# An eight-layer attention and feed-forward network: linear attention with keys and queries in turn, three small layers in one stage, and reordered weight, attention and sign-network steps

**Profile.** The page is one execution under the profiler, slowest core; times in us unless marked ns, Lnnn a source line. Parts: engine busy times, 40 slices in busy tenths (PEclk is TensorE's granted clock), DMA queues, the critical chain, the costliest instruction groups (busy, mean ns, idle before and its releaser), DMA issues. The chain is left out here.

```text
span 3511.7 us, 51596 instructions
## 1 busy us (share of the span) xinstructions
PE 3156.7 (90%) x16656; PEld 2483.3 (71%) x16656; DVE 1873.4 (53%) x3153; ACT 1447.9 (41%) x4444; POOL 1122.5 (32%) x1018
## 2 busy tenths in 40 slices
PE   5999958888857779999999999977999999999978
PEld 4888734444436547888888888755788888888856
DVE  6344356776736646555555555555544444444455
ACT  2222169889832224444444444312333333333323
POOL 1232324444420223343333334324422222222114
PEclk8999979999988889999999999989999999999998
DMA  4333331000001111111111111001111111111101
GB/s 146 102 90 98 104 97 28 18 27 27 13 7 72 39 37 40 52 40 52 40 34 49 40 52 40 16 9 36 42 52 39 51 39 51 39 51 39 45 17 48
DMA packets 171151, 167.84 MB, mean 48 GB/s; under 512 B 10864, under 2 KB 142576, under 8 KB 164512
## 3 DMA queue, kind: packets, MB, share of 16 engines
q1 hardware_dynamic: 171040, 166.33, 15.7%
HBM read 127.50 MB, written 38.80 MB: 47 GB/s over the span
## 5 line engine op out<-in xcount | busy, mean ns | idle before, releaser
L836 DVE TENSOR_TENSOR X<-X,at_ps_wo 128x512 f32<-128x512 f32 x128 | 88.1, 688 | 371.8 <-PE at_ps_wo L700 371.8
L1340 DVE TENSOR_TENSOR at_q_tok<-at_ps_q,at_rr 128x512 f32<-128x512 f32 x128 | 88.2, 689 | 315.2 <-POOL at_rr L1100 315.2
L598 POOL TENSOR_TENSOR at_prob<-at_prob,at_rc 128x1024 f32<-128x1024 f32 x32 | 61.0, 1906 | 602.4 <-DVE at_rc L865 602.4
L2510 ACT ACTIVATE lin_q<-lin_ps_a,lin_qmax 128x64 f32<-128x64 f32 x1024 | 248.4, 532 | 0.0
L1247 ACT ACTIVATE at_q_tok<-at_ps_q 128x128 f32<-128x128 f32 x512 | 134.9, 278 | 243.6 <-PE at_ps_q L1143 243.6
L342 PE MATMUL kv_bank<-kv_w_hi,kv_ct_hi 128*128 128x512 f32 x512 | 208.5, 407 | 22.8 <-DVE kv_w_lo L260 22.7
L1196 PE MATMUL at_ps_wo<-at_wo_hi,at_ot_hi 128*128 128x512 f32 x512 | 212.1, 414 | 12.2 <-DVE at_ot_lo L1324 12.2
L700 PE MATMUL at_ps_wo<-at_wo_hi,at_ot_hi 128*128 128x512 f32 x512 | 213.3, 417 | 10.6 <-DVE at_ot_lo L824 10.6
L1143 PE MATMUL at_ps_q<-at_wq_hi,at_xt_hi 128*128 128x512 f32 x512 | 216.3, 423 | 6.5 <-POOL at_wq_lo L1084 3.9
L644 PE MATMUL at_ps_q<-at_xt_hi,at_wq_hi 128*128 128x512 f32 x512 | 213.8, 417 | 5.7 <-DVE at_xt_lo L884 5.7
L773 ACT CAST at_ot_hi<-at_ps_pv 128x512 fp32r<-128x512 f32 x128 | 75.1, 586 | 327.6 <-PE at_ps_pv L687 327.5
(11 more groups left out here) (336 smaller groups left out, 8562.4 us busy)
## 6 DMA issues: line engine op xcount, KB each, us to landing
at_v_raw<-v_scratch SPq DMA_DIRECT2D x256, 128.0 KB, 3.0
v_scratch<-kv_vsb SPq DMA_DIRECT2D x32, 512.0 KB, 3.6
kT_scratch<-kv_kts SPq DMA_DIRECT2D x32, 512.0 KB, 4.1
at_wq_raw<-wq_dram SPq DMA_DIRECT2D x16, 1024.0 KB, 5.0
at_k<-kT_scratch SPq DMA_DIRECT2D x64, 256.0 KB, 2.7
at_wo_raw<-wo_dram SPq DMA_DIRECT2D x16, 1024.0 KB, 5.2
lin_ctx<-ctx_dram SPq DMA_DIRECT2D x32, 256.0 KB, 4.1
kv_kts<-wkv_dram SPq DMA_DIRECT2D x4, 1024.0 KB, 5.7
```

Source lines behind the costliest of these rows:

```text
L598: nc.gpsimd.tensor_tensor(half, half, over_keys(rc[:, :]), ALU.mult).then_inc(s["prob"], 1)
L836: nc.vector.tensor_tensor(tile, tile, wo_ps[:, :], ALU.add).then_inc(s["xacc"], 1)
L1340: nc.vector.tensor_tensor(q_tok[:, t % 2, :, :], q_ps[t % 2][:, :, :], rr[:, t % 2, :].unsqueeze(2).to_broadcast([P, GROUP, HD]), ALU.mult)\
L2510: ex = nc.scalar.activation(q[:, u, i, DH0 * h:DH0 * h + DH0], queries_ps(i)[:, DH0 * h:DH0 * h + DH0], ACT.Exp, bias=qmax[:, u, i, h:h + 1])
```

**Timings so far.**

| quantity | value |
|---|---|
| time, median of 3 runs | 3517.8 us (3515.54 to 3519.45) |
| profiled execution | 3513.53 us, span 3511.7 us |
| TensorE busy, share of span | 3156.7 us, 90% |
| VectorE | 1873.4 us, 53% |
| ScalarE | 1447.9 us, 41% |
| GpSimd | 1122.5 us, 32% |
| mean granted TensorE clock | 0.956 |

**Task.**

```python
B, S, D = 32, 64, 512                       # x and ctx_4096 are (32, 64, 512)
x = x + _L0_xattn_ref(_layernorm(x), ctx_4096, ...)   # linear attention over the 64 rows, 8 heads
x = x + _L0_ffn_ref(_layernorm(x), ...)               # 8 low-rank experts (rank 16), soft routing
x = x + _L1_xattn_ref(_layernorm(x), ctx_4096, ctx_4096)  # channel heads of width 8
x = x + _L1_ffn_ref(_layernorm(x), ...)               # dense 512 x 512, weights from a 4-bit table
x = x + _L2_xattn_ref(_layernorm(x), ctx_4096, mask, ...) # softmax attention, RMS norm of q and k
x = x + _L2_ffn_ref(_layernorm(x), ...)               # three layers of +1/-1 weights, relu between
x = x + _L3_xattn_ref(_layernorm(x), ctx_4096, ...)   # softmax attention with biases
x = x + _L3_ffn_ref(_layernorm(x), ...)               # sign weights with routed scales
...
# inside _L0_xattn_ref, after q = Wq x and k, v = Wkv context
q = softmax(split_heads(q), axis=-2) * scale     # over the 64 channels of a head
k = softmax(split_heads(k), axis=-1)             # over the 512 positions
ctx = einsum('bhdn,bhen->bhde', k, v)
out = einsum('bhde,bhdn->bhen', ctx, q)          # then Wout, a bias, a norm over channels
...
# inside _L1_xattn_ref: qh softmax over 8 channels, kh softmax over positions
kvs = einsum('bnhd,bnhe->bhde', kh, vh)
out = einsum('bnhd,bhde->bnhe', qh, kvs)
```

**Change tried.**

- Linear attention: key and query logits of unit j follow each other on three PSUM banks, with a bank each for transposed keys and queries; the mixing of a tile moves into the next period and its last steps into the one after. The query maximum is subtracted by VectorE into SBUF, and one exponential of 512 columns replaces eight of 64 with a bias each. Rounded contexts and inputs get two buffers.
- First stage: the eight blocks of weights are loaded through six places instead of two, tile 0 is worked on between their roundings, and the table steps move to tiles 1 to 3, three entries per two tiles behind them. The loads of x move into its last tile.
- Experts, channel heads and table layer become one stage of six steps, unrolled, each layer a group behind the one before. All transposes share two PSUM banks. The norms are applied by ScalarE as scale and bias; the table product is three products of rounded halves instead of one in full float32.
- RMS attention: the norm of the first four tiles is applied before the statistics of the next.
- Sign network: order of passes layer 1 of a group, layer 0 of the next, layer 2 of the group, over six PSUM banks; weights of layers 1 and 2 are made by GpSimd; transposes of a group are placed ahead.

```diff
 
 
-STAGES = [stage_linear, stage_lora, stage_channel_heads, stage_lut, stage_attention_rms, stage_signed,
+STAGES = [stage_linear, stage_trio, stage_attention_rms, stage_signed,
           lambda c: stage_attention(c, 3), stage_scaled]
 
...
@@ -114,7 +111,8 @@
         kts, vsb = sb("kts", [P, 2, KVH, P]), sb("vsb", [P, 2, KVH, HD])
 
         w_raw = [x[:, :, :, :].rearrange("p (a n) h m -> p (a n h m)", a=2).rearrange("p (k m) -> p k m", k=KC)
-                 for x in (kts, vsb)]
+                 for x in (kts, vsb)] + [tiles_of_x(i) for i in range(4)]
+        PLACE = (0, 1, 2, 3, 4, 5, 2, 3)
         bank = [ctx.enter_context(nc.psum_tensor(f"kv_bank{i}", [P, 512], F32)) for i in range(6)]
         trp = [ctx.enter_context(nc.psum_tensor(f"kv_tr{i}", [P, 4, P], F32)) for i in range(2)]
...
         def tiles(eng, tile):
 
-            with eng.Fori(0, TILES // 2 - 1) as it:
+            for t in range(1, 4):
+                tile(t, t % 2, None)
+            with eng.Fori(0, (TILES - 6) // 2) as it:
                 for u in range(2):
-                    tile(it, u, True)
-            for u in range(2):
-                tile(TILES // 2 - 1, u, u == 0)
+                    tile(it * 2 + 4 + u, u, it)
+            for t in range(TILES - 2, TILES):
+                tile(t, t % 2, None)
+
+        later = lambda t: not isinstance(t, int) or t < TILES - 1
...
+            load_ct(0, 0)
             for i in range(BLOCKS):
-                if i >= 2:
-                    sp.wait_ge(s["w_lo"], i - 1)
-                sp.dma_start(w_raw[i % 2], ins["wkv"][:, :, HALF * i:HALF * i + HALF]).then_inc(s[f"w_in{i % 2}"], 16)
...
+                if i >= 6:
+                    sp.wait_ge(s["w_lo"], PLACE[i] + 1)
+                sp.dma_start(w_raw[PLACE[i]], ins["wkv"][:, :, HALF * i:HALF * i + HALF]).then_inc(s[f"w_in{PLACE[i]}"], 16)
...
+                if not later(t):
+                    sp.wait_ge(s["entry"], (LUT + 1) * KC)
                     sp.dma_start(c.w1, w1).then_inc(s["lut_out"], 16)
+                    for x in (0, 1, 3):
+                        sp.dma_start(tiles_of_x(x), ins["x"][:, 4 * x:4 * x + 4, :]).then_inc(s["x_in"], 16)
...
-
+                    if not later(t) and layer == 0:
+                        sp.wait_ge(s["lut_out"], 16)
+                        sp.dma_start(w1, ins["x"][:, 8:12, :]).then_inc(s["x_in"], 16)
+
...
+            sp.wait_ge(s["x_in"], 64)
...
+            split(0, 0)
             for i in range(BLOCKS):
-                act.wait_ge(s[f"w_in{i % 2}"], 16 * (i // 2) + 16)
-                nc.scalar.copy(w_hi[:, :, HALF * i:HALF * i + HALF], w_raw[i % 2]).then_inc(s["w_hi"], 1)
-            act.wait_ge(s["w_lo"], BLOCKS)
+                weights_rounded(i)
+                if i in (2, 3):
+                    squares(0, i - 2)
+                if i == 5:
+                    act.wait_ge(s["w_lo"], 2)
+                    values_out(0, 0)
+                    values_out(0, 1)
+            split(1, 1)
...
-            steps = [(step, p) for p in range(BITS) for step in (shift, place, join)]
...
+            def table_work(t, u, it):
+
+                if isinstance(t, int) and t < 4:
+                    if t == 1:
+                        dve.wait_ge(s["lut_in"], 32)
+                        dve.wait_ge(s["iota"], 2)
+                        for p in range(2):
+                            shift(p), place(p), join(p)
+                    elif t == 2:
+                        shift(2), place(2), join(2)
+                        shift(3)
+                    else:
+                        place(3), join(3)
+                        as_numbers()
+                elif it is None:
+                    if t == TILES - 2:
+                        entry(LUT - 1)
+                else:
+                    for e in range(1 + u):
+                        entry(it * 3 + u + e)
...
             split(0, 0)
-            dve.wait_ge(s["lut_in"], 32)
-            dve.wait_ge(s["iota"], 2)
-            for step, p in steps[:3]:
-                step(p)
             for i in range(BLOCKS):
-                dve.wait_ge(s["w_hi"], i + 1)
-                cols = slice(HALF * i, HALF * i + HALF)
-                nc.vector.tensor_tensor(w_lo[:, :, cols], w_raw[i % 2], w_hi[:, :, cols].bitcast(F32),
-                                        ALU.subtract).then_inc(s["w_lo"], 1)
-                step, p = steps[3 + i]
-                step(p)
-            for step, p in steps[3 + BLOCKS:]:
-                step(p)
...
+                weights_rest(i)
+                if i == 3:
+                    mean_squares(0)
+                if i == 4:
+                    keys_normed(0)
+                if i == 5:
+                    dve.wait_ge(s["row_in"], 64)
+                    nc.vector.tensor_tensor(kqw[:, :], kqw[:, :], qw[:, :], ALU.mult).then_inc(s["kqw"], 1)
+            keys3_copied(0)
+            split(1, 1)
+            values3_out(0)
+            keys3_out(0)
...
@@ -919,15 +985,18 @@
             for x in ("shift", "ptlo", "otlo", "xacc"):
                 dve.sem_inc(s[x], LEAD[x])
             x_stats(0)
+            for x in range(XB):
+                x_normed(x)
+            x_rest(0)
+            x_normed(XB)
+            for x in range(1, 4):
+                x_rest(x)
             x_stats(1)
-            for x in range(XB + 1):
+            for x in range(4, 4 + XB):
                 x_normed(x)
-            x_step(0)
             x_stats(2)
-            x_step(1)
-            x_step(2)
-            x_step(3)
             x_stats(3)
+            x_normed(4 + XB)
             dve.wait_ge(s["row_in"], 32 if rms else 16)
...
 
...
+
...
+        bias = sb("bias", [P, D])
...
+
+        class Part:
...
+        k_ps, u_ps = (pb(x, [P, 512]) for x in ("k", "u"))
...
+        T_USES = [(kind, 0, u) for kind in "xcw" for u in range(4)]
+        for g in range(GROUPS + 1):
+            if 1 <= g < GROUPS:
+                T_USES += [("x", g, u) for u in range(4)]
+            if 1 <= g:
+                T_USES += [("b", g - 1, u) for u in range(4)]
+                T_USES += [("u", g - 1, u) for u in range(4)]
+            if g + 1 < GROUPS:
+                T_USES += [("c", g + 1, u) for u in range(4)]
+        T_FREED_BY = {"x": "xt", "w": "w_lo", "c": "kt", "b": "c_added", "u": "x_lo"}
...
+
+            def share(g, u):
+                n = 4 * g + u
+                dve.wait_ge(s["nd"], n + 1)
+                nc.vector.reciprocal(rcq[:, u % 2, :, :], sums_ps).then_inc(s["rcq"], 1)
+                dve.wait_ge(s["rcq"], n + 1)
...
+            for g in range(GROUPS + 2):
+                if 0 < g < GROUPS:
+                    if g + 1 < GROUPS:
+                        key_max(g + 1)
+                    router(g)
+                if 1 <= g <= GROUPS:
+                    share(g - 1, 0)
+                if 0 < g < GROUPS:
+                    routed(g)
+                if 1 <= g <= GROUPS:
+                    share(g - 1, 1)
+                    channel_add(g - 1, 0)
+                if g >= 2:
+                    lut_add(g - 2, 0)
+                if 1 <= g <= GROUPS:
+                    share(g - 1, 2)
+                    channel_add(g - 1, 1)
+                    share(g - 1, 3)
+                    channel_add(g - 1, 2)
+                if g >= 2:
+                    lut_add(g - 2, 1)
+                if 1 <= g <= GROUPS:
+                    channel_add(g - 1, 3)
+                    stats("u", g - 1, up_, "c_added")
+                if g >= 2:
+                    lut_add(g - 2, 2)
+                if g < GROUPS:
+                    for u in range(4):
+                        lora_add(g, u)
+                if 1 <= g <= GROUPS:
+                    x_rest(g - 1, 0)
+                    x_rest(g - 1, 1)
+                if g + 1 < GROUPS:
+                    stats("l", g + 1, lp)
+                if g >= 2:
+                    lut_add(g - 2, 3)
+                if 1 <= g <= GROUPS:
+                    x_rest(g - 1, 2)
+                    x_rest(g - 1, 3)
+                if g < GROUPS:
+                    stats("c", g, cp, "l_added")
+                if g + 1 < GROUPS:
+                    contexts(g + 1)
...
+            def lut_product(g, u, half):
+                if half == 0:
+                    pe.wait_ge(s["x_lo"], 4 * g + u + 1)
+                    if 4 * g + u:
+                        pe.wait_ge(s["u_added"], 4 * g + u)
+                for k in range(2 * half, 2 * half + 2):
+                    for i, (x, w_) in enumerate(((x_hi, w_hi), (x_hi, w_lo), (x_lo, w_hi))):
+                        mm = nc.tensor.matmul(u_ps[:, :], x[:, u, k, :], w_[:, k, :], start=k == 0 and i == 0,
+                                              stop=k == KC - 1 and i == 2)
+                if half:
+                    mm.then_inc(s["mm"], 1)
...
+            for g in range(GROUPS + 2):
+                if 0 < g < GROUPS:
+                    lora_in(g)
+                for u in range(4):
```

(292 more changed lines are left out.)

1178 lines of the change are left out of this document (591 added, 587 removed).

**After the run.** Change in run time: -2.2%.

The changed kernel takes 3438.3 us (median of 4 runs, 3435.7 to 3439.8) against 3516.7 us for the kernel before, run beside it: a ratio of 0.978 (95% interval 0.976 to 0.979), 78 us less. The profiled execution took 3438.5 us, with a span of 3436.8 us. The forecast was 3380 us in a range of 3340 to 3430, so the time fell, but lies 8 us above the range.

What follows compares the result with a forecast made beforehand. Each of four changed stretches was given its own limit, in linear attention VectorE near 29 us per tile. Gains summed to 146 us, giving 3372 us; 8 us left for handshakes between engines made 3380 us, range 3340 to 3430.

Steps and rivals of the forecast that it cites:

- Linear attention: Linear-attention stage: period falls from about 33.5 to 30.5 us with VectorE as limit; 15 periods give 45 us.
- First stage: First 52 us: VectorE, busy for 35.5 us, loses table work from the path of the weights; 10 us gained.
- Sign network: Sign network, 139 us for 106 of TensorE: its waits between layers close, 14 us gained.
- the drain: End of the linear-attention stage, 41 us with no engine busy for more than 21.2 us: shortens by perhaps 12.
- the exchange of exponentials: Linear attention: eight 512-column exponentials replace the small ones; ScalarE falls from 30 to about 20 us per tile, VectorE takes 5.5 more.
- Three small layers: Three small layers, 236 us: overlap as one wavefront, slightly less TensorE work, two boundaries gone; 175 us expected, 60 gained.
- the forecast's worry: Small layers, part of the slower case: the wavefront with only two transpose banks gains nothing.
- Earlier loads of x and the attention's reordered start: Loads of x moved earlier and the attention's start reordered: 5 us gained together.
- The rival: Linear stage's chain on three banks stalls VectorE, period 37 us (+52 us), wavefront gains nothing: about 3545 us; slower 0.03.

**Why the prediction was right in direction and wrong in size.**

**What the gain of 78 us is made of.** Faster was right; 138 us (3380) were forecast. The largest part of the gain is one that was forecast small: in the first stage weights pass through six staging places, tile 0 is worked on between them, and the table steps leave their path. With this stage alone in the kernel before, the time fell by 32 us (3486.2 against 3518.6, ratio 0.991). The joined small layers gave 20.7 us and the sign network 13.6 us between the traces. The linear attention was to give 57 us and gave 2.5, since one subtraction on GpSimd, placed last in each period, held TensorE for 5.4 us. That is the main cause of the miss; the small layers, 39 us short, are the second.

**Linear attention, forecast 45 us by a shorter period and 12 us in the drain: 2.5 us came.** The forecast of the busy times was good: VectorE was to be busy for about 29 us per tile and was busy for 28.0; ScalarE was to fall from 30 to about 20 us and fell to 21.8. The step that failed is the one from the busiest engine to the period, which took VectorE's 29 us plus a little to be the period of 30.5 us. It left out that the new order puts GpSimd's subtraction for the next context behind the last query share of the period, and TensorE's first logits behind that. TensorE stood still 5.4 us in each period (69.7 us in 440 us), VectorE 5.2 us of 33.2, and the period stayed at its old 33.5 us less 0.3. The diff told it: before, two of the period's eight query shares still followed this subtraction on GpSimd; afterwards it stood behind all that the period has. With that subtraction and the rounding ahead of it moved to the middle of the period, the period fell to 28.7 us, the linear stage from 578.9 to 514.3 us and the kernel to 3373.9 us (ratio 0.960). The stage then gave 67 us where 57 were forecast. That this kernel comes close to the 3380 us of the forecast is partly luck: the first stage gave 23 us more than its 10 and the small layers 39 us less than their 60.

The drain did not give its 12 us either. The stage can be cut at the start of its first key logits and of its last query logits: the filling went from 15.6 to 13.8 us, the logits of the 16 tiles from 517.5 to 520.8, and the drain behind them from 48.3 to 44.3. With the subtraction moved the logits took 456.3 us and the drain still 44.3.

**What the exchange of exponentials is worth.** The forecast credited the gain to the exchange: one exponential of 512 columns and a subtraction on VectorE for eight of 64 columns. In the old order, keys first and queries after, the exchange alone gave 5 us of 3518.6 (ratio 0.9987, 0.9978 to 0.9997). VectorE was then 91% busy in the query half of a period and TensorE 94% in the key half, and eight periods in a row look like this; TensorE also waited 2.9 us per tile for VectorE's mixed contexts, 1.1 before. The interleaved order with the subtraction in its place but the small exponentials kept ran at 3447.9 us, and its linear stage took 582.9 us, as long as before, with ScalarE at 89%. Neither part moves the stage; together they take 67 us from it. The forecast used shares over the whole stage, which hide two limits that take turns. That these two limits are why the exchange alone gave nothing is read from the busy shares of the two halves; no run relieved one of them by itself.

**TensorE's clock.** The gaps also lowered the clock. Ahead of a gap of 5.4 us matmuls started 0.23 us apart at a granted clock of 1.00, which is 2.4 GHz; behind it, for 588 to 592 us, 0.43 us apart at 0.50, which is 1.2 GHz. Behind each of the 13 gaps between 500 and 940 us the first 4 us were granted 0.50 to 0.63. The stretch as a whole was granted 0.91, before 0.97, and 0.97 again once the gap was closed. The Trainium skill, page "TensorE: Matmul & The Clock Gate", section "HAM oscillation — how this bites in real kernels", describes a matmul kernel in which a wait for DMA that returns in each iteration lets the clock fall each time. This trace agrees for a wait on another engine, with 1.00 ahead of the gap and 0.50 behind it. In a period TensorE was busy for 27.4 us with the gap and for 25.9 without it, so gap and clock came to 6.9 us. The period fell by 4.5 of them, since TensorE then waited 2.0 us in each for VectorE's subtraction (25.8 us in 13 waits).

**Three small layers, forecast 60 us: 20.7 us came.** The wavefront was to remove most of TensorE's idle time. The sum of it stayed: 53.9 us idle of 236 before, 56.1 of 216 after. The gain is as large as what TensorE has less to do, 182.1 us busy before and 159.9 after, at a granted clock of 0.87 in both. With the table product taken back to float32, 10 us more work, the stage grew by 8.4 us. The other 12 us were not undone in a run; the two matmuls per piece by which the channel heads mix and sum (128 of 128 columns and 128 of 16) became one of 144 columns, which with the 64 instructions more of the table product gives the fall from 960 to 896. The forecast counted on 175 us, less than the 182 for which TensorE had been busy, and called the shrinking of its work small. TensorE's waits before (us, times, longest us):

```profile
PE chan_a L2176 <- ACT chan_ctx L2158: 23.2, 4, 10.6
PE lora_tr L1533 <- DVE lora_ln_xln L398: 14.5, 1, 14.5
PE lora_tr L1544 <- DVE lora_low L1501: 8.3, 4, 2.1
PE lut_tr L1626 <- DMA lut_w<-w_scratch: 8.2, 1, 8.2
```

These four make 54 us. The wavefront closed most of them and opened others of the same sum. Where the idle time lies afterwards is read from the trace of the changed kernel alone:

```profile
990.00:1088.00 98.00, 65.00 (x393) 54.91 (x394) 50.63 (x121) 44.44 (x84) 17.14 (x39) 0.81 0.28 105
1088.00:1170.00 82.00, 69.66 (x384) 57.78 (x384) 52.89 (x125) 27.33 (x48) 18.35 (x28) 0.90 0.00 1
1170.00:1206.00 36.00, 25.23 (x123) 19.41 (x122) 14.48 (x27) 4.96 (x8) 6.69 (x8) 0.98 0.00 0
```

Of the 56 us, 33 lie in the first 98 us, before the third layer's first product at 1088.8 us, and 11 in the last 36. Four groups through three layers are mostly fill and drain here, and the forecast's 175 us left only about 15 us for both above the 160 us of TensorE's work. TensorE's waits of the stage are many and small (start: norm of the first layer, then the queries' exponential, then a shared transpose bank, then the transposed keys):

```profile
PE trio_ps_t L1883 <- ACT trio_l_xln L1803: 10.1, 1, 10.1
PE trio_ps_n L1946 <- ACT trio_e L1822: 7.2, 1, 7.2
PE trio_ps_t L1883 <- DVE trio_x_lo L1730: 6.6, 3, 2.7
PE trio_ps_k L1927 <- ACT trio_kt L1797: 5.9, 4, 4.0
```

That two shared transpose banks leave the wavefront no gain was the forecast's worry; they account for 6.6 us of the waits, where a subtraction of inputs (`trio_x_lo`) had to free a bank, and for 4.4 more, where one of weights (`trio_w_lo`) had to. Which of these waits a better order would remove was not tried, and stays open.

**First stage, forecast 10 us and some of 5 for earlier loads of x: 32.7 us came.** The mechanism was right, the size was not. The forecast looked at VectorE's load in the first 52 us only. It left out what TensorE can make up: that engine had been idle for 38.0 of the first 60 us and was idle for 14.1 after, and matmuls that had run there at a clock of 0.86 ran at full clock. The first 85 us before, the same after, and the next 25 us after:

```profile
0.00:85.00 85.00, 44.10 (x166) 34.32 (x167) 54.40 (x43) 26.14 (x50) 13.50 (x19) 0.86 0.47 144
```

```profile
0.00:85.00 85.00, 70.89 (x315) 56.99 (x316) 50.76 (x45) 32.64 (x73) 7.91 (x14) 1.00 0.56 179
85.00:110.00 25.00, 25.00 (x117) 20.34 (x116) 10.92 (x14) 5.34 (x21) 1.64 (x1) 1.00 0.37 104
```

From 85 us on TensorE never pauses in either kernel until the stage drains (117 instructions in 25 us), so the lead of 149 instructions at 0.214 us each, about 32 us, is nearly the whole gain. The last weight block was finished about 16 us earlier (its subtraction on VectorE began at 33.7 us instead of 49.9), and tile 0's products ran between the blocks. Which of the three, the six places, tile 0 between the blocks or the table steps moved, carries most of it was not tried apart.

**Sign network, forecast 14 us: 13.6 us came,** with TensorE busy for 103.4 us of 120.4 where it had been 106.0 of 134.0. The waits closed as forecast, from 28 to 17 us idle.

**Earlier loads of x and the attention's reordered start, forecast 5 us.** The loads gave nothing: with x loaded in the first stage and the old linear attention behind it, the linear stage took 581.8 us, 581.4 before. The RMS attention took 1.8 us less; the code behind it, which is unchanged, took 3.6 us less in the same two executions, so 1.8 us is not clear of chance.

**The rival** of the forecast, that VectorE's chain through three rotating banks would stretch the period to 37 us, is refuted: with the late subtraction moved, the same chain on the same banks kept VectorE 96% busy in a period of 28.7 us.

**What to carry to other kernels.**

When an order is changed, list for each engine what now stands last in a period and who waits for it first in the next; an engine at 47% use can set the period by one instruction of 2.3 us in the wrong place. Read shares of busy time by phase and not over the stage, since two engines that take turns at the limit each look free on average; here taking 10 us per tile off ScalarE gave 5 us in the old order and 74 in the interleaved one. For a wavefront ask how much idle time its fill and drain add: with four groups and three layers they left the sum where it was.

**What the runs showed of the hardware.**

VectorE's subtraction of the rounded inputs (`lin_xs`), which reads two operands in SBUF, became slower when GpSimd's work fell beside it. From the view of the tile, in the kernel before, the changed kernel and the one with the context's subtraction moved to the middle of the period (ns min/median/max):

```profile
L2375 DVE TENSOR_TENSOR lin_xs<-lin_xln,lin_xs x32: 684/686/690, 463.2 to 958.6; 64x512 fp32r<-64x512 f32 x32
```

```profile
L2649 DVE TENSOR_TENSOR lin_xs<-lin_xln,lin_xs x32: 684/686/1423, 429.8 to 907.1; 64x512 fp32r<-64x512 f32 x32
```

```profile
L2649 DVE TENSOR_TENSOR lin_xs<-lin_xln,lin_xs x32: 685/1143/1657, 428.0 to 845.8; 64x512 fp32r<-64x512 f32 x32
```

The same instruction takes 686 ns or up to 1657 ns. The Trainium skill, page "SBUF — State Buffer", section "🔬 SBUF: two separate sides", says that VectorE and GpSimd share a pair of ports under an exclusive lock: of a VectorE instruction with two SBUF inputs and a GpSimd instruction that reads SBUF, the one that starts first has the pair to its end, and the other blocks. The timelines agree. In the kernel before GpSimd did nothing from 656.0 to 663.3 us, and two of these subtractions took 1.40 us:

```profile
658.11 1.40 DVE L2375 TENSOR_TENSOR lin_xs<-lin_xln,lin_xs 64x512 fp32r<-64x512 f32 x2 [0.17 <-ACT lin_xs L2499]
```

With the context's subtraction moved they began beside it and took 2.32 us, and GpSimd's next instruction, which takes 1.04 us elsewhere, took 1.29:

```profile
583.80 2.32 DVE L2649 TENSOR_TENSOR lin_xs<-lin_xln,lin_xs 64x512 fp32r<-64x512 f32 x2
```

```profile
581.73 2.39 POOL L2595 TENSOR_TENSOR lin_cs<-lin_ctx,lin_cs 64x1024 fp32r<-64x1024 f32 x1
584.28 1.29 POOL L2602 TENSOR_TENSOR lin_q<-lin_q,lin_qrcp 128x512 f32<-128x512 f32 x1 [0.16 <-POOL lin_cs L2595]
```

A small instruction can pay as much. VectorE's `tensor_scalar` on 128x8 values in SBUF took 172 ns in the kernel before. In the changed kernel one took 0.56 us: it began 0.51 us into a query share of GpSimd and ended 0.03 us behind it.

```profile
585.07 0.56 DVE L2705 TENSOR_SCALAR lin_cvar<-lin_cvar 128x8 f32<-128x8 f32 x1
```

```profile
584.56 1.04 POOL L2602 TENSOR_TENSOR lin_q<-lin_q,lin_qrcp 128x512 f32<-128x512 f32 x1 [1.46 <-DVE lin_qrcp L2674]
```

No run here took GpSimd's instruction away while leaving VectorE's.
